# Halves of Q and K on one engine, an earlier copy of the accumulators, and a later place for the burst of maxima, in a chain of attention layers

## The diff under test

Both halves of Q and K come from VectorE, the high one ahead of the low one; before, ScalarE made the high one. ScalarE's copy of the accumulators stands ahead of the third exponential of its step, not behind it. TensorE's burst stands behind scores 0 and 1 and the attend, not ahead of them. The prologue ahead of the units keeps its order and its engines.

```diff
@@ ScalarE, unit @@
                         exponentials(u, s, step, 1)
-                        exponentials(u, s, step, 2)
                         if step % 4 == 1:
                             take_avs(step_count(u, s, step - LAG), quarter_count(u, s, quarter), quarter % 2)
+                        exponentials(u, s, step, 2)
...
-                        elif kind in "QK":
-                            if kind == "Q" and i == 0:
-                                act.wait_ge(stacked, u * (16 * STACK_DMAS * NG) + 16 * STACK_DMAS * (s + 2))
-                                act.wait_ge(bias_taken, u + 1)
-                            out = q_high[s] if kind == "Q" else k_high[s]
-                            high(bank, count, out, qk_bias[:, "QK".index(kind), s:s + 1], i)
@@ TensorE, unit @@
                     for step in range(STEPS):
+                        for g in range(2):
+                            scores(u, s, step, g)
+                        attend_before(u, s, step)
                         what = burst_of(s, step, last)
                         if what:
...
                             burst(burst_count(u, s, step) - 1, group, n)
-                        for g in range(2):
-                            scores(u, s, step, g)
-                        attend_before(u, s, step)
                         scores(u, s, step, 2)
                         scores(u, s, step, 3)
@@ VectorE @@
+            def high(bank, count, high_of, bias, half):
+                dve.wait_ge(ring_full, count)
+                nc.vector.tensor_scalar(high_of[:, half * HALF:(half + 1) * HALF], bank, bias, None,
+                                        ALU.add).then_inc(high_made, 1)
...
-                            low(bank, high_count(u, s, 2 * k + i), (q_high[s], k_high[s])[k], (q_low, k_low)[k],
-                                qk_bias[:, k, s:s + 1], i)
+                            if k == 0 and i == 0:
+                                dve.wait_ge(stacked, u * (16 * STACK_DMAS * NG) + 16 * STACK_DMAS * (s + 2))
+                                dve.wait_ge(bias_taken, u + 1)
+                            high_of = (q_high[s], k_high[s])[k]
+                            high(bank, count, high_of, qk_bias[:, k, s:s + 1], i)
+                            low(bank, high_count(u, s, 2 * k + i), high_of, (q_low, k_low)[k], qk_bias[:, k, s:s + 1], i)
```

## What the kernel has to compute

```python
h = _group_norm(xf, gn_gamma, gn_beta)
qkv = jnp.einsum('oc,bcn->bon', w_qkv, h) + b_qkv[None, :, None]
q, k, v = jnp.split(qkv, 3, axis=1)              # each to (b, HEADS, 32, n), n = 1024
sim = jnp.einsum('bhdi,bhdj->bhij', q, k) * scale
attn = jax.nn.softmax(sim, axis=-1)
out = jnp.einsum('bhij,bhdj->bhid', attn, v)
out = jnp.einsum('oc,bcn->bon', w_out, out) + b_out[None, :, None]
return out.reshape(b, c, height, width) + x
```

## The kernel as it stood

| what | value |
|---|---|
| time, median of 3 | 2956.96 us (2956.55 to 2960.1) |
| the profiled execution | 2958.99 us, span 2956.6 us |
| TensorE matmul busy | 2628.1 us, 89% |
| VectorE busy | 1971.6 us, 67% |
| ScalarE busy | 1767.9 us, 60% |
| GpSimd busy | 1727.9 us, 58% |

### One profiled run, no edit

How to read it: one execution, slowest core, us unless ns; L and a number is a source line. 1 busy time by engine, 2 the same in 40 slices (tenths; PEclk the granted TensorE clock), 3 DMA queues, 4 the chain that set the end, 5 groups by cost and what they waited for, 6 DMA issues and landing times. The chain is left out here.

```text
span 2956.6 us, 71090 instructions
## 1 busy us (share of the span) xinstructions
PE 2628.1 (89%) x26258; PEld 1410.0 (48%) x26258; DVE 1971.6 (67%) x2256; ACT 1767.9 (60%) x3076; POOL 1727.9 (58%) x1146
## 2 busy tenths in 40 slices
PE   3698898999989998899998989999699999997989
PEld 1344444444444444444444444444345545553986
DVE  6777777768777677777777777685356555553434
ACT  1366676666666666677666766666455565655202
POOL 3376777777777776777777777777722333322230
PEclk8799999999999999999999999999899999998989
DMA  4001111011110101111001110101000000001432
GB/s 164 23 23 24 34 32 26 23 24 24 31 37 23 24 23 24 35 33 24 23 24 27 30 35 23 24 23 37 1 1 1 1 1 1 1 1 28 111 90 113
DMA packets 76685, 92.09 MB, mean 31 GB/s; under 512 B 14528, under 2 KB 47296, under 8 KB 75968
## 3 DMA queue, kind: packets, MB, share of 16 engines
q1 hardware_dynamic: 76352, 87.37, 11.2%
HBM read 28.33 MB, written 8.39 MB: 12 GB/s over the span
## 5 line engine op out<-in xcount | busy, mean ns | idle before, releaser
L437 POOL TENSOR_TENSOR pair_sum<-probs 128x1024 f32<-128x1024 f32 x512 | 1211.4, 2366 | 590.0 <-ACT probs L511 589.6
L511 ACT ACTIVATE probs<-ring_ps 128x512 f32<-128x512 f32 x2048 | 1126.9, 601 | 555.0 <-PE ring_ps L711 549.0
L856 DVE TENSOR_REDUCE part_max<-quad_ps 128x4 f32<-128x2048 f32 x512 | 1169.1, 2283 | 202.6 <-PE quad_ps L701 196.9
L711 PE MATMUL ring_ps<-q_stack,k_stack 97*128 97x256 f16 x4096 | 635.3, 278 | 5.5 <-ACT probs L511 5.5
L723 PE MATMUL avs_ps<-probs,v_keys 128*32 128x256 f32 x8224 | 561.7, 392 | 7.0 <-POOL pair_sum L437 2.4
L711 PEld LDWEIGHTS ring_ps<-q_stack,k_stack 97*128 97x128 f16 x4096 | 307.9, 98 | 376.5 <-issue 215.0
L1159 POOL TENSOR_TENSOR prob_part<-prob,prob_part 128x1024 f16<-128x1024 f32 x64 | 136.1, 2126 | 385.1 <-ACT prob_part L1219 385.1
L701 PE MATMUL quad_ps<-k_high,q_high 32*128 32x512 f16 x2048 | 209.0, 398 | 167.4 <-DVE part_max L856 127.3
L723 PEld LDWEIGHTS avs_ps<-probs,v_keys 128*32 128x32 f32 x8224 | 217.9, 110 | 213.7 <-issue 95.6
L728 PE MATMUL avs_ps<-pair_sum,ones 128*32 128x256 f32 x4112 | 319.0, 382 | 0.0
L701 PEld LDWEIGHTS quad_ps<-k_high,q_high 32*128 32x128 f16 x2048 | 52.2, 92 | 320.9 <-DVE part_max L856 228.8
(11 more groups left out here) (249 smaller groups left out, 3659.4 us busy)
## 6 DMA issues: line engine op xcount, KB each, us to landing
q_stack<-q_high SPq DMA_DIRECT2D x256, 64.0 KB, 2.0
k_stack<-k_high SPq DMA_DIRECT2D x256, 64.0 KB, 2.0
style<-style_in SPq DMA_DIRECT2D x16, 1024.0 KB, 10.6
X<-x_in SPq DMA_DIRECT2D x8, 1024.0 KB, 15.6
q_stack<-q_low SPq DMA_DIRECT2D x128, 64.0 KB, 2.0
k_stack<-k_low SPq DMA_DIRECT2D x128, 64.0 KB, 2.0
out<-X SPq DMA_DIRECT2D x8, 1024.0 KB, 4.0
probs<-w_in SPq DMA_DIRECT2D x2, 1024.0 KB, 8.7
```

The source lines that it names most:

```text
L437: nc.gpsimd.tensor_tensor(pair_sum[step % 2][:], probs_of[:, :, 0:QUARTER], probs_of[:, :, QUARTER:2 * QUARTER], ALU.add).then_inc(add_don ...
L511: nc.scalar.activation(probs[step % 4][:, g, :], bank_of(s, step, g, is_last(u)), ACT.Exp, scale=HEAD_SCALE).then_inc(act_free, 1)
L711: last = nc.tensor.matmul(out[:, kb * QUARTER:(kb + 1) * QUARTER], k_stack[s][0:MAX_ROW + 1, g, j * P:(j + 1) * P], q_stack[s][0:MAX_ROW + ...
L856: nc.vector.reduce_max(part_max[:, :, i, half], quad_ps[:], AX.X).then_inc(quad_free, 1)
```

## Forecast, written ahead of the run

TensorE was taken as the limit in the two multi-head layers' sixteen units; 4.1 us in and 3.7 us out per unit made 0.4 us per unit, 6 us in all, giving 2963 us, with a range of 2925 to 2992 us.

## Measured

Change in run time: -0.61%.

The kernel after takes 2939.93 us (median of 4 runs, 2938.28 to 2942.01) against 2957.71 us before: a ratio of 0.9939, with a 95% interval of 0.9922 to 0.9956. It is 18 us faster, where 2963 us was forecast. The profiled execution took 2939.82 us, its span is 2937.8 us.

A forecast was written before the change was run, and what follows sets the result against it.

The forecast's parts named there:

- the high halves were put at 1.0 us per unit: High halves on VectorE: bank free some 0.8 us late at second group's first Q half, about 0.2 at first output item.
- 3.1 in and 3.7 out: Per unit, 3.1 us of new score-tile bank waits against 3.7 us of waits ahead of the burst removed.
- The earlier copy helps it.: ScalarE's earlier accumulator copy helps an inversion delay the next reduction less, about 0.6 us instead of 1.6; no separate size.
- About 3.7 of the 5.6 us per unit of waits for the maxima go; the rest stays, where the statistics fill VectorE.: TensorE's waits ahead of the burst for the previous burst's reduction: about 3.7 of 5.6 us per unit would go.
- The fourth score tile waits 0.25 us for its bank in about 12 steps per unit, 3.1 us.: In steps without a projection behind them, the fourth score tile waits 0.25 us for an exponential; 3.1 us per unit.
- The low half of Q in the second group frees its bank 0.8 us too late.: At the second group's first Q half, VectorE makes the high half in series, so the bank frees some 0.8 us late.
- The 0.2 us forecast for the first output item: At the first output item, the bank would come free about 0.2 us too late with high halves on VectorE.
- The other side, 2915 us,: Strongest contrary case: existing waits swallow the bank wait, the removed 3.7 us per unit count fully, ending near 2915 us.

## Review

### Why the forecast missed

The kernel got faster, by 18 us, and the forecast of +6 us was wrong in sign. The main cause of the gain is ScalarE's copy of the accumulators one exponential earlier. With that copy alone moved, the kernel took 2916.5 us, 39 us less than the kernel before; with the later burst alone, 2958.7 us, 3 us more than the kernel before; with both, 2924.0 us, 35 us less than with the later burst alone; with the high halves on VectorE as well, that is the whole change, 2939.9 us. So the earlier copy was worth 35 to 39 us in both settings in which it was tried, and the high halves cost about 16 us on top of the other two. The later burst cost about 3 us alone and about 8 beside the earlier copy; that is hardly clear of the scatter, for in the profiled executions a unit took 123.94 us with both and 123.81 with the earlier copy alone, 2 us over 15 units. The whole change without the earlier copy, and the high halves alone, were not run.

The earlier copy gains by two different ways. With the burst in its old place it lets VectorE's inversion start 0.8 us sooner, and a small copy of the normalisation's constants then comes ahead of GpSimd's addition and not under it: 1.71 us per unit at that step and 0.78 two steps later. With the later burst that hold is already short (0.55 us, and the step takes 3.16 us with the later burst alone as in the kernel after) and the inversion no longer waits for the accumulators. There ScalarE's copy had stood between two exponentials whose scores were ready, and kept a score tile waiting 0.59 us in two steps of every unit; one exponential earlier it runs while ScalarE waits for scores. These two steps fell from 4.14 to 3.65 us, and the unit by 2.10 us in all, from 126.04 to 123.94. The kernel after shows the same: these steps take 3.65 us, and its inversions do not wait inside the units. So the wait of the score tile accounts for about half of the 2.10 us; most of the rest lies at the other steps in which the accumulators are copied (0.45 us), at step 9 of the first group (0.43) and over the loop's boundary (0.33), and no run shows why for the last two.

In the forecast's own sum the high halves were put at 1.0 us per unit, and cost 1.06 (125.00 against 123.94 us). The other two parts together were put at 3.1 in and 3.7 out, 0.6 us gained; they gained 2.28 (126.22 to 123.94 us). That difference turned the sign.

- **"The earlier copy helps it."** This step failed, and it is the one that turned the sign. The direction was right, but the copy got no term of its own beyond its part in the 3.7 us, though a row of the trace had the inversion waiting 1.10 us for the accumulators; it gave 2.1 us per unit on top of the later burst and 2.4 us alone. That it would stand between the exponentials for which score tiles wait once the burst is late, and that moving it takes this wait away, was not in the forecast.
- **"About 3.7 of the 5.6 us per unit of waits for the maxima go; the rest stays, where the statistics fill VectorE."** This failed too. The wait went from 127.3 to 36.7 us, 6.0 us per unit over 15 units, all of it but the prologue's 36. The later burst alone does this as well, and yet the kernel took 2958.7 us, since 5.0 us per unit of waits for exponentials and 1.2 us at step 9 of the first group came in: this miss alone did not make the gain. Behind the statistics stood a copy of two elements per partition with 1.94 us. That was not its own length but the time until GpSimd's addition ended: the copy ran to the addition's end within 0.05 us in the kernels before and after (1.94 and 0.55 us), took 2.30 us when it started just behind the addition's start, and 0.15 us when it came ahead of it. With the small copies written as sums over one element they took about 0.2 us or less with the addition running, the step behind them fell from 4.56 to 2.84 us, and the kernel before from 2955.8 to 2916.4 us. The Trainium skill, in SBUF — State Buffer, section "Who interferes with whom", says that a VectorE copy in a two-port mode and a GpSimd instruction share a pair of ports that one of them holds for its whole length, and that a reduction never takes it. The trace agrees on the times of both: the copy waits for the rest of the addition, the sum for none; the ports themselves do not show in it.
- **"The fourth score tile waits 0.25 us for its bank in about 12 steps per unit, 3.1 us."** The mechanism was right, its size a little small (and 12 times 0.25 is 3.0, not 3.1): in eight steps without an item the burst now repeats after 3.17 us instead of 2.84 or 2.95, 2.4 us per unit, and in all TensorE's wait for the exponentials ahead of score tiles rose by 57.4 us, 3.8 us per unit over 15 units, in 14 steps of a unit and not 12. With the burst between score tiles 0 and 1 the wait was gone in the steps without an item, and they took 2.85 us.
- **"The low half of Q in the second group frees its bank 0.8 us too late."** Right: step 10 of the group went from 4.14 to 4.96 us, and to 4.17 with the high halves back on ScalarE. The 0.2 us forecast for the first output item did not show: the output steps of the first group took the same within 0.01 us with the high halves on either engine.
- **Not foreseen:** steps with a projection got 0.10 us shorter (4.14 to 4.04 us). Before, a burst followed the projection 0.31 us after its last matmul began; now score tiles follow it after 0.21 us, and the burst costs the same 0.33 us in its new place. At eleven such steps per unit that is about 1 us. Why the burst starts later behind a projection was not tried.
- **The other side, 2915 us,** had been argued from score tiles' waits for their banks that would be swallowed by other waits. They were not swallowed; the kernels that came near that time had no late burst at all.

What stays open are two places. The last and first steps of a unit, over the loop's boundary, took together 9.94 us before, 10.56 after, 10.52 with the later burst alone, and 8.77 with the small copies written as sums. Step 9 of the first group, where TensorE waits for GpSimd's half of the normalised input, took 5.97 us before and 6.62 after; it is 5.97 in every kernel with the burst further ahead and 6.6 to 7.2 in the three with the burst behind the attend, so the rise comes with the later burst. Why is not shown for either.

### What to carry to other kernels

Before a row's duration goes into a sum, hold it against its twins: an instruction of two elements that takes 1.94 us beside one that takes 0.15 is waiting, and what ends with it says for whom. Small VectorE copies on the path do well as reductions where GpSimd is busy. And where a change has three parts, a wait that two of them remove is counted once, and a part can gain by another way beside the others than alone: here the part that looked like a detail made the gain, and the other two gave back about half of it.

### What was not expected of the hardware

- A VectorE copy of 2 elements per partition lasted as long as GpSimd's 2.37 us addition had still to run, 0.55 to 2.30 us, and 0.15 us with none running. Another one, of four elements for the bias of Q and K, took 0.44 us in the kernel before and 1.65 us in the kernel after, where it ended with an addition as well:

```profile
998.14 2.37 POOL L437 TENSOR_TENSOR pair_sum<-probs 128x1024 f32<-128x1024 f32 x1
998.88 1.65 DVE L978 COPY qk_bias<-vec 128x4 f32 x1
```

- The periods of the steps repeated to 0.01 us over 15 units in nearly all steps, all but those over the loop's boundary and, with the later burst, step 9 of the first group. A table of mean times by step accounts for 18 us in 2957.
